# Expert weights transposed and split inside the first attention of the set-up pass, instead of behind it

**Profiler page.** The page is one execution under the profiler, slowest core; times in us unless marked ns, Lnnn a source line. Parts: engine busy times, 40 slices in busy tenths (PEclk is TensorE's granted clock), DMA queues, the critical chain, the costliest instruction groups (busy, mean ns, idle before and its releaser), DMA issues.

```text
span 832.5 us, 17428 instructions
## 1 busy us (share of the span) xinstructions
PE 666.6 (80%) x6941; PEld 492.2 (59%) x6941; DVE 503.3 (60%) x1225; ACT 339.5 (41%) x773; POOL 132.5 (16%) x243
## 2 busy tenths in 40 slices
PE   3459983777999787888999787888998799884697
PEld 2237852455776556755776556755786478553386
DVE  1534356656544598776544598776544888753666
ACT  0142333275532335455532435455543343453431
POOL 5300115000102233000102133000112130002000
PEclk9759975689998899999998899999998799998799
DMA  7560005000001400000000000000000000000000
GB/s 144 128 109 1 2 1 103 2 1 3 2 2 32 72 2 1 11 5 3 2 2 1 1 2 1 11 6 2 2 2 2 0 1 11 6 2 2 1 2 13
DMA packets 23932, 14.36 MB, mean 17 GB/s; under 512 B 14510, under 2 KB 23726, under 8 KB 23854
## 3 DMA queue, kind: packets, MB, share of 16 engines
q1 hardware_dynamic: 23246, 12.72, 8.0%
q10 hardware_dynamic: 608, 0.55, 0.3%
HBM read 12.18 MB, written 1.09 MB: 16 GB/s over the span
## 4 chain that ended last, share of the span: by engine, by line
PE 54%; DVE 22%; ACT 13%; issue 6%; DMA 1%; POOL 1%; SPq 1%; POOLq 0%; ACTq 0%; DVEq 0%
PE bank L733 8%; PE bank L877 7%; ACT pt L1017 6%; PE bank L822 5%; DVE hid L1541 4%; PE bank L601 4%; PE bank L803 3%; PE bank L715 3%; PE bank L762 3%; PE bank L859 3%; PE bank L721 2%; PE bank L860 2%; DVE gsum L1531 2%; PE bank L716 2%; PE bank L691 2%
## 5 line engine op out<-in xcount | busy, mean ns | idle before, releaser
L1371 DVE TENSOR_REDUCE pmax<-bank 128x1 f32<-128x512 f32 (+14 forms) x252 | 133.7, 541 | 100.2 <-PE bank L765 56.5
L1017 ACT ACTIVATE pt<-bank 128x512 f32<-128x512 f32 (+5 forms) x308 | 136.4, 484 | 113.3 <-PE bank L721 33.9
L859 PE MATMUL bank<-ht_m,wt_hi 128*128 128x384 bf16 (+3 forms) x264 | 89.8, 347 | 33.4 <-DVE hid L1541 32.7
L877 PE MATMUL bank<-w2s,hid 128*128 128x128 f32 (+4 forms) x792 | 106.5, 277 | 0.4 <-DVE hid L1541 0.4
L877 PEld LDWEIGHTS bank<-w2s,hid 128*128 128x128 f32 (+2 forms) x792 | 100.4, 188 | 6.5 <-issue 1.5
L1050 ACT ACTIVATE silu<-bank 128x384 f32<-128x384 f32 (+2 forms) x132 | 59.5, 464 | 101.3 <-PE bank L860 100.4
L733 PE MATMUL bank<-v,pt 128*128 128x65 f32 (+3 forms) x648 | 88.8, 281 | 5.7 <-ACT pt L1017 5.7
L860 PE MATMUL bank<-ht_m,wt_lo 128*128 128x384 bf16 (+3 forms) x264 | 88.8, 343 | 0.0
L733 PEld LDWEIGHTS bank<-v,pt 128*128 128x128 f32 (+3 forms) x648 | 78.5, 187 | 15.2 <-issue 5.0
L1541 DVE TENSOR_TENSOR hid<-bank,silu 128x384 f32<-128x384 f32 (+2 forms) x132 | 65.8, 519 | 34.8 <-ACT silu L1050 34.1
L803 PE MATMUL bank<-fqm,fk 128*128 128x128 bf16 x576 | 61.3, 221 | 16.9 <-ACT pt L1017 15.1
(11 more groups left out here) (242 smaller groups left out, 1241.7 us busy)
## 6 DMA issues: line engine op xcount, KB each, us to landing
xs<-in_x SPq DMA_DIRECT2D x8, 1024.0 KB, 10.6
hid<-in_w SPq DMA_DIRECT2D x4, 320.0 KB
out_dram<-res SPq DMA_DIRECT2D x4, 192.0 KB, 2.3
pt<-bias_ext SPq DMA_DIRECT2D x1, 576.0 KB, 4.3
hid<-in_w SPq DMA_DIRECT2D x1, 340.0 KB, 6.6
hid<-in_tok_w SPq DMA_DIRECT2D x4, 72.0 KB
out_dram<-res SPq DMA_DIRECT2D x4, 64.0 KB, 1.6
const<-in_const ACTq DMA_DIRECT2D x1, 212.5 KB, 3.0
```

What stands on the lines that cost most here:

```text
L859: nc.tensor.matmul(dst, wt(wt_hi, first + c, r), ht_m[:, a:z], start=True, stop=False)
L877: last = nc.tensor.matmul(dst[0:w, C * e0:C * (e0 + ne)], hid[0:r, t % 2, c, q0:q0 + w], w2s[0:r, C * blk:C * (blk + ne)], start=(c == 0), ...
L1017: nc.scalar.activation(pt[0:kw, g % PT_RING, 0:m * w], bank[plan.exp_bank[g]][0:kw, 0:m * w], ACT.Exp, scale=scale_).then_inc(s_exp, 1)
L1371: nc.vector.tensor_reduce(parts[:, n:n + 1], bank[g % 2][0:w, 0:cols[1] - cols[0]], AX.X, ALU.max).then_inc(s_red, 1)
```

**Timings so far.**

| | before |
|---|---|
| median of three runs | 829.92 us (828.97 to 832.03) |
| profiled execution | 834.3 us, span 832.5 us |
| TensorE matmul busy | 666.6 us, 80% of the span |
| VectorE busy | 503.3 us, 60% |
| ScalarE busy | 339.5 us, 41% |
| GpSimd busy | 132.5 us, 16% |
| mean granted TensorE clock | 0.898 |
| chain that ended last | TensorE 54%, VectorE 22%, ScalarE 13%, issue 6% |

**Computes.**

```python
h = tok(x, W)                       # patches of 16, stride 8, real FFT, projection to 64
h = concatenate([h, txt], axis=1)   # 512 + 32 tokens
h = h + attn(layernorm(h))          # one head of 64, relative bias; layer norm of its output
h = h + ffn(layernorm(h))           # see below

def ffn(x, ...):
    h = rmsnorm(x, ln1_w)
    q, k, v = h @ wq.T, h @ wk.T, h @ wv.T      # 4 heads of 16, 2 key heads, rotary, causal
    x = x + softmax(q k / sqrt(16)) v @ wo.T
    flat = rmsnorm(x, ln2_w)
    weights = top2(softmax(flat @ router_w.T))  # 8 experts
    for e in range(8):
        hh = silu(flat @ w1[e].T) * (flat @ w3[e].T)    # 170 wide
        out = out + weights[:, e] * (hh @ w2[e].T)
    return x + out
```

**Patch.** The seven `wt` and three `w2` groups are taken out of the steps behind the attention and placed among the 97 steps of `A1`, before steps 12, 20, 28, 36, 44, 52, 60, 68, 76 and 84. They become small jobs, on banks 6 and 7 in turn with `T1`, where before they used banks 0 to 5 and waited for the attention to be through with them. The semaphores of their own give way to those of the jobs. The transposes, casts, subtractions and copies themselves stay as they are.

```diff
-WEIGHTS_AT = [2, 3, 4, 5, 7, 8, 10, 12, 13, 14]
+A1_WEIGHTS = place(A1, (WEIGHTS, [(2 * n + 3) * len(A1) // (2 * len(WEIGHTS) + 4) for n in range(len(WEIGHTS))]))
...
-ORDER += of_pass(-1, A1 + place(X_END + HEADS, (TOK_X + TOK_HEAD, START_AT[:len(TOK_X + TOK_HEAD)]), (WEIGHTS, WEIGHTS_AT)))
+ORDER += of_pass(-1, A1_WEIGHTS + place(X_END + HEADS, (TOK_X + TOK_HEAD, START_AT[:len(TOK_X + TOK_HEAD)])))
...
-    JOBS = {"tok", "tokT", "qkv1", "proj", "qkv2", "wo", "router", "stack1", "stack2", "T1", "T2"}
+    JOBS = {"tok", "tokT", "qkv1", "proj", "qkv2", "wo", "router", "stack1", "stack2", "T1", "T2", "wt", "w2"}
...
                     if n == 0:
                         pe.wait_ge(s_const, 16)
                         pe.wait_ge(s_nat, 16 * 24)
-                        pe.wait_ge(s_red, plan.scores["wt", 0])
-                        pe.wait_ge(s_exp, plan.exps["wt", 0])
-                        pe.wait_ge(s_ao1, NT)
-                    if n >= 4:
-                        pe.wait_ge(s_lo, n - 3)
+                    o, _ = job("wt", b, n)
                     for k in wt_banks[n]:
                         r = nat_rows(k)
-                        last = nc.tensor.transpose(bank[n % 4][:, (k % 4) * P:(k % 4) * P + r], nat[0:r, k, :], ident[0:r, 0:r])
-                    last.then_inc(s_trn, 1)
+                        last = nc.tensor.transpose(o[:, (k % 4) * P:(k % 4) * P + r], nat[0:r, k, :], ident[0:r, 0:r])
+                    last.then_inc(s_job, 1)
 
                 def w2_weights(b, n):
                     pe.wait_ge(s_c2b, 1)
+                    o, _ = job("w2", b, n)
                     for k in w2_banks[n]:
-                        last = nc.tensor.transpose(bank[3 + n][:, (k % 8) * C:(k % 8 + 1) * C], c2b[:, k, :], ident[0:C, 0:C])
-                    last.then_inc(s_trn, 1)
+                        last = nc.tensor.transpose(o[:, (k % 8) * C:(k % 8 + 1) * C], c2b[:, k, :], ident[0:C, 0:C])
+                    last.then_inc(s_job, 1)
...
                 def weights(b, n):
 
-                    act.wait_ge(s_trn, n + 1)
+                    o, _, _ = job("wt", b, n)
                     for k in wt_banks[n]:
                         r = nat_rows(k)
-                        last = nc.scalar.copy(wt_hi[:, k * P:k * P + r], bank[n % 4][:, (k % 4) * P:(k % 4) * P + r])
+                        last = nc.scalar.copy(wt_hi[:, k * P:k * P + r], o[:, (k % 4) * P:(k % 4) * P + r])
                     last.then_inc(s_hi, 1)
...
                 def weights(b, n):
 
+                    o, _, s = job("wt", b, n)
                     dve.wait_ge(s_hi, n + 1)
                     for k in wt_banks[n]:
                         r = nat_rows(k)
-                        last = nc.vector.tensor_tensor(wt_lo[:, k * P:k * P + r], bank[n % 4][:, (k % 4) * P:(k % 4) * P + r],
+                        last = nc.vector.tensor_tensor(wt_lo[:, k * P:k * P + r], o[:, (k % 4) * P:(k % 4) * P + r],
                                                        wt_hi[:, k * P:k * P + r], ALU.subtract)
-                    last.then_inc(s_lo, 1)
+                    last.then_inc(s, 1)
```

More of the change, by code:

```diff
@@ L438, in program @@
         s_rel, s_cast, s_wcast, s_zero, s_c2b = (sem(n) for n in ("s_rel", "s_cast", "s_wcast", "s_zero", "s_c2b"))
-        s_tokw, s_tokc, s_trn, s_hi, s_lo, s_wa = (sem(n) for n in (
-            "s_tokw", "s_tokc", "s_trn", "s_hi", "s_lo", "s_wa"))
+        s_tokw, s_tokc, s_hi, s_wa = (sem(n) for n in (
+            "s_tokw", "s_tokc", "s_hi", "s_wa"))
         wt_banks = [range(a, min(a + 4, NWT)) for a in range(0, NWT, 4)]
@@ L461, in program @@
         s_sc, s_red, s_st, s_exp, s_used = (sem(n) for n in ("s_sc", "s_red", "s_st", "s_exp", "s_used"))
-        s_masks, s_w2c, s_qm = sem("s_masks"), sem("s_w2c"), sem("s_qm")
+        s_masks, s_qm = sem("s_masks"), sem("s_qm")
         s_diag, s_ident4 = sem("s_diag"), sem("s_ident4")
@@ L630, in project @@
                     if name == "qkv2" and b == k == 0:
-                        pe.wait_ge(s_lo, 1)
+                        taken(pe, "wt", 0, 0)
                     o, _ = job(name, b, k)
@@ L743, in S2 @@
                         if b == 0:
-                            pe.wait_ge(s_lo, len(wt_banks))
-                            pe.wait_ge(s_w2c, len(w2_banks))
+                            for k in range(len(wt_banks)):
+                                taken(pe, "wt", 0, k)
+                            for k in range(len(w2_banks)):
+                                taken(pe, "w2", 0, k)
                         for k in range(6):
@@ L1288, in weights @@
                         r = nat_rows(k)
-                        last = nc.vector.tensor_tensor(wt_lo[:, k * P:k * P + r], bank[n % 4][:, (k % 4) * P:(k % 4) * P + r],
+                        last = nc.vector.tensor_tensor(wt_lo[:, k * P:k * P + r], o[:, (k % 4) * P:(k % 4) * P + r],
                                                        wt_hi[:, k * P:k * P + r], ALU.subtract)
-                    last.then_inc(s_lo, 1)
+                    last.then_inc(s, 1)
                 def w2_weights(b, n):
-                    dve.wait_ge(s_trn, len(wt_banks) + n + 1)
+                    o, _, s = job("w2", b, n)
                     ks = w2_banks[n]
-                    nc.vector.tensor_copy(w2s[:, ks[0] * C:ks[0] * C + len(ks) * C], bank[3 + n][:, 0:len(ks) * C]).then_inc(s_w2c, 1)
+                    nc.vector.tensor_copy(w2s[:, ks[0] * C:ks[0] * C + len(ks) * C], o[:, 0:len(ks) * C]).then_inc(s, 1)
                 def tok(b, g):
```

**After the run.** Run time stayed within half a per cent, up by 0.32%.

| | before | after |
|---|---|---|
| median | 833.07 us (20 runs, 828.97 to 835.39) | 834.93 us (20 runs, 833.06 to 838.72) |
| ratio, 95% interval | | 1.0032 (1.0019 to 1.0044) |
| profiled execution | 834.3 us, span 832.5 us | 835.73 us, span 833.9 us |
| TensorE matmul busy | 666.6 us | 661.4 us |
| VectorE busy | 503.3 us | 503.7 us |

By the ratio of the timed runs the kernel is slower by 0.0032 x 833.07 = 2.7 us (1.6 to 3.7); the two medians alone differ by 1.9 us, which lies inside that interval. The kernel before has also been timed more often by now: its median over 20 runs is 833.07 us, where the first three runs gave 829.92 us.

A forecast was written before the change was run, and what follows sets the result against it. TensorE was taken to bound the set-up attention, a chain of small dependent steps, mostly on VectorE, the stretch behind: 829.9 + 3.7 + 0.5 - 3.2 = 830.9 us, range 827.3 to 834.3.

The forecast's parts named there:

- The starting point: Whole kernel: the forecast's changes were added to a time before of 829.9 us.
- TensorE is full in the attention, so transposes cost their own time there, 3.7 us: Set-up pass's attention: 25 groups of four expert-weight transposes' worth, 0.41 us each, cost about 2.6 us; w2's 18 about 1.1.
- short waits, 0.5 us, since ScalarE and VectorE are half idle: Same attention: casts and subtractions fit half-idle engines, but stand among exponentials and score maxima and share two banks: 0.5 us added.
- a chain of small steps, mostly on VectorE, loses 3.2 us behind the attention: Behind the attention, up to the second attention's first scores: subtractions, four transposes and a w2 copy come off, about 3.2 us.
- 1.75 plus a part of 0.6: Centring after the projection: a wt_lo subtraction holds it 1.75 us; four transposes and a late w2 copy hold another 0.6.
- the transposes were mostly out of the way: Behind the attention: weight transposes mostly lie off the limiting chain; only the four ahead of the projection were counted on it.

**Why the prediction was wrong.**

The prediction was 830.9 us, in a range from 827.3 to 834.3, with the likeliest outcome within 0.5%. Measured were 834.93 us, 0.32% slower than before (0.19 to 0.44): the direction and the class were right, the time lies outside the range, and the loss was put at 1.0 us where it is 2.7 us (1.6 to 3.7) by the ratio and 1.9 us by the medians. Three things missed to the same side: the starting time, the price inside the attention, and what comes off behind it.

**The main cause of the loss** is that the moved work costs more inside the attention than it gives back behind it: about 5.1 us against 2.2 us. In a stretch of the attention in which both traces have a granted clock of 1.00 throughout, nine of the ten groups of weights lengthen it by 39.73 - 35.39 = 4.34 us, and the remaining group pushes the next matmul by 0.72. With the weights prepared at both places the kernel took 1.0066 of the time before, 5.5 us more (3.6 to 7.4), which agrees. The stretch behind the attention became 2.19 us shorter in the two traces.

**The starting point.** The prediction added its sum to 829.92 us, a median of three runs. Over 20 runs the same kernel has 833.07 us. That alone is 3.1 of the 4.0 us by which the time was missed; the same sum on 833.07 would have given 834.1 us, inside the range that was stated. Three runs between 829.0 and 832.0 us said too little, and the profiled execution's own 834.3 us beside them was the hint.

**Step "TensorE is full in the attention, so transposes cost their own time there, 3.7 us": the mechanism was right, the size too small.** Every one of the ten groups pushes the next matmul back. With every transpose done twice, the second ones cost 3.9 us at a clock of 1.00, with no new gap on TensorE. But the first ones cost more than the 0.41 us per four on which the sum rests: four transposes push by 0.43 to 0.72 us, and the 18 of w2 by 1.55 us together instead of 1.1; all pushes add up to 4.7 us. With the gap of the next step this would be 5.5 us; the 5.1 that are seen are less, and the 0.4 between them aren't explained. The attention's plain growth in the two traces, 3.79 us, is lower because of the clock: in the trace after the change it rose 1.9 us sooner at the attention's start, ahead of anything that had been moved, which is luck, and it didn't fall under the last matmuls.

**Step "short waits, 0.5 us, since ScalarE and VectorE are half idle": the size was near, the reason was weak.** One gap of 0.78 us came, where casts stand on ScalarE ahead of a small copy that the next scores wait for. But with casts, subtractions and copies doubled, the attention grew by another 7.65 us: 2.5 us of gaps on TensorE, and most of the rest from a clock of 0.50 for 6.8 us in a stretch that otherwise has 1.00. Half idle by the windows wasn't half free: each step of the attention's loop (scores, row maximum, a transposition, a copy, next scores) waits for the one before it on another engine. That its slack is about one group's work is a reading of these two runs.

**Step "a chain of small steps, mostly on VectorE, loses 3.2 us behind the attention": this one failed, it lost 2.19.** The gain on VectorE came as forecast: the centring after the projection came 2.58 us sooner against the attention's end (1.75 plus a part of 0.6 was forecast), and the later subtraction ahead of the squares gave another 0.83 of its 0.89 us. But the centring isn't on the chain that ended last, in the kernel before either. That chain runs through TensorE's token matmuls of the next image, whose result VectorE takes ahead of the normalisation. In the kernel before, transposes of weights (1.90 us) stood on it just ahead of these matmuls, and a subtraction of 0.83 us behind them, so it was not true that the transposes were mostly out of the way. Both came off, and the matmuls began 1.87 us sooner against the attention's end. Yet their first half took 5.93 us instead of 4.28, since 4.5 of the 5.93 us had a granted clock of 0.50, against 1.5 of the 4.28. That left 1.08 of the 2.58 us.

The clock is a consequence of the move and not of chance alone. Without the transposes TensorE waited 2.11, 0.95 and 0.66 us between the attention and the token matmuls; the clock fell to 0.50 at 115.1 us, with the attention's end at 111.7, and came back at 121.9, within these matmuls. In the two kernels with transposes behind the attention their first half took 4.28 and 4.13 us, in the three without them and without added matmuls 5.93, 5.95 and 6.22 us. With 56 small matmuls put into TensorE's waits the clock stayed at 1.00, both halves took 7.13 us instead of 9.35, and the stretch behind the attention shrank by 1.88 us more, to 4.07 us less than before the change. That kernel took 831.96 us, 0.9999 (0.9982 to 1.0017) of the time before. Not all of that is the stretch's own: by its 1.88 us alone about 0.8 of the 2.7 us of loss would remain, and the rest came in later stages, where the clock was higher and nothing had been added.

The Trainium skill, page "TensorE: Matmul & The Clock Gate", Part 1, says that the throttled level is the default and that activity releases it, and that the number of matmuls at the low level differs between runs of the same kernel. The traces agree: only 0.50 and 1.00 are held, the added matmuls kept 1.00, and the clock of the first attention rose at 65.9 us in the kernel before and at 63.9 us in the kernel after, ahead of the first moved group.

**What stays open.** The two traces differ by 1.5 us, the timed runs by 2.7 us. Inside the attention the difference in the clock accounts for about 1.3 us, which closes the gap: 5.1 - 2.2 = 2.9. What the stretch behind gives back is known less well. With the weights prepared at both places it took 41.34 us, against 42.21 before the change with the same work in it, because the clock fell later (at 116.6 us instead of 106.8); measured against that trace, the move gives back only 1.32 us. Runs of the kernel before spread over 829.5 to 835.1 us at mean clocks from 0.898 to 0.910, so single traces carry the luck of the clock in this size.

**What to carry to other kernels.**

Before moving work out of a stretch of small dependent steps, ask what it costs where it goes: in a stretch where TensorE has no gaps, every transpose costs its own time (0.43 to 0.72 us for four of 128x128 in float32 here), and the stretch it leaves gives back only what was on its chain. Read that chain from the trace, through every engine, before pricing what comes off: here the longest gain on VectorE (1.75 us) wasn't on it. Taking TensorE work out of a stretch in which TensorE half waits can also make the next matmuls slower: look at the granted clock under the first long matmuls behind a wait. Compare two traces only over stretches in which both have the same clock. And for a change of a few microseconds, take the starting time from many runs, not from three.

**What the runs showed of the hardware that was not expected.**

- The clock fell to 0.50 inside a stretch in which TensorE was busy for 8.12 of 10 us, behind a gap of 1.42 us and a smaller one of 0.46 ahead of it, and again behind one of 1.22 us. After the change, with one gap of 0.78 us in the same stretch, it stayed at 1.00.
- In the kernel before, the clock fell at 106.8 us behind gaps of only 0.29 and 0.43 us. After the change the same matmuls with the same two gaps kept 1.00 to the end of the attention.
- 56 matmuls whose result nobody reads, 3.65 us of TensorE's time in all, made the stretch behind them 1.88 us shorter.
- One kernel, timed 23 times in one job, spread over 5.6 us (829.52 to 835.14).
